# Storing the rows' scale factors in a table in a graph-attention kernel, instead of computing them twice

**Profiler page.** One profiled execution on the slowest core, in us unless ns is written; L12 is line 12 of the kernel. 1 busy time (PEld: TensorE's weight loads), 2 busy tenths in 40 slices (PEclk: granted clock), 3 DMA queues, 4 the chain that ended last, 5 costly groups with the idle time before them and its releaser, 6 DMA issues.

```text
span 2163.7 us, 65797 instructions
## 1 busy us (share of the span) xinstructions
PE 1949.4 (90%) x20917; PEld 1870.4 (86%) x20917; DVE 1872.0 (87%) x5702; ACT 1489.5 (69%) x3684; POOL 1531.0 (71%) x1583
## 2 busy tenths in 40 slices
PE   4758999999999999999999999999999999999996
PEld 4658889999999998999999999989999998899996
DVE  6648888889888988898889998988889888998895
ACT  2336777777777777777777777777777777777774
POOL 1067777777777777777777777777777777777770
PEclk8579999999999999999999999999999999999997
DMA  3443333433333333433334333433433333433331
GB/s 113 138 135 117 114 115 121 122 118 117 118 117 118 117 118 117 119 118 117 118 118 119 117 118 118 118 117 117 118 117 118 117 118 118 119 119 122 121 102 16
DMA packets 156133, 250.93 MB, mean 116 GB/s; under 512 B 51776, under 2 KB 116416, under 8 KB 156096
## 3 DMA queue, kind: packets, MB, share of 16 engines
q1 hardware_dynamic: 105920, 147.62, 22.3%
q0 software_dynamic: 50176, 102.86, 16.5%
HBM read 236.51 MB, written 13.83 MB: 116 GB/s over the span
## 4 chain that ended last, share of the span: by engine, by line
PE 53%; issue 23%; ACT 12%; POOL 6%; DVE 3%; DMA 2%; ACTq 1%; SPq 0%; DVEq 0%; POOLq 0%
PE pag L522 16%; PE pz L499 9%; PE pz L501 9%; PE pz L508 6%; POOL gx L440 5%; ACT mt L712 5%; PE pnd L538 5%; PE pmt L516 3%; ACT zr L650 2%; DMA px<-x_in 2%; PE pch L608 2%; ACT off L662 2%; PE pch L556 1%; ACT rs L659 1%; ACT neg L656 1%
## 5 line engine op out<-in xcount | busy, mean ns | idle before, releaser
L440 POOL DMA_INDIRECT gx<-xl_tab,edg x1568 | 1523.4, 972 | 583.9 <-issue 477.5
L499 PE MATMUL pz<-w_e,ea 128*128 128x128 f32 x3136 | 569.8, 281 | 7.5 <-DMA gx<-xl_tab,edg 7.3
L700 ACT ACTIVATE m<-m 128x1792 f32<-128x1792 bf16 x112 | 393.1, 3510 | 141.6 <-PE pag L522 138.6
L499 PEld LDWEIGHTS pz<-w_e,ea 128*128 128x128 f32 x3136 | 451.6, 192 | 11.9 <-issue 8.1
L501 PE MATMUL pz<-gx,ident 128*128 128x128 f32 x2240 | 435.4, 276 | 0.0
L522 PE MATMUL pag<-msg,m 128*128 128x136 f32 x3136 | 388.1, 282 | 1.8 <-DVE msg L1013 1.8
L522 PEld LDWEIGHTS pag<-msg,m 128*128 128x128 f32 x3136 | 374.6, 191 | 2.2 <-DVE msg L1013 2.1
L839 DVE SCALAR_TENSOR_TENSOR zl<-pz,zr 128x512 f32<-128x512 f32 x336 | 198.7, 592 | 172.2 <-ACT zr L650 172.1
L501 PEld LDWEIGHTS pz<-gx,ident 128*128 128x128 f32 x2240 | 342.4, 193 | 0.0
L508 PE MATMUL pz<-xrw,mt 128*128 128x128 bf16 x4704 | 336.2, 219 | 0.0
L508 PEld LDWEIGHTS pz<-xrw,mt 128*128 128x128 bf16 x4704 | 301.7, 98 | 5.3
(11 more groups left out here) (152 smaller groups left out, 3174.7 us busy)
## 6 DMA issues: line engine op xcount, KB each, us to landing
ea<-ea_t_in SPq DMA_DIRECT2D x112, 896.0 KB, 4.7
gx<-xl_tab,edg POOLq DMA_INDIRECT x1568
xq<-x_in SPq DMA_DIRECT2D x112, 64.0 KB
xw<-x_in SPq DMA_DIRECT2D x112, 64.0 KB
out_rows<-ob SPq DMA_DIRECT2D x112, 64.0 KB
px<-x_in SPq DMA_DIRECT2D x33, 192.0 KB, 2.4
xl_tab<-pf SPq DMA_DIRECT2D x33, 192.0 KB, 1.9
drow<-dst_row_in SPq DMA_DIRECT2D x112, 56.0 KB
```

Source lines behind the costliest of these rows:

```text
L440: pool.indirect_dma_start(out=gx[:, j, c, :], out_offset=None, in_=xl_tab, in_offset=bass.IndirectOffsetOnAxis(ap=edg[:, j, 0, c:c + 1], a ...
L499: pe.matmul(pz[:, q % 2, k], ea[:, (j - 1) % 2, (c0 + k) * P:(c0 + k + 1) * P], w_e[:], start=k == 0, stop=False)
L700: nc.scalar.activation(m32[:, i], m16[:, (j - 1) % UN].rearrange("p n c -> p c n")[:, 0:CH], ACT.Copy).then_inc(a_m32, 1)
```

**Old kernel.**

- median of 3 runs: 2165.68 us (2163.55 to 2165.92)
- the profiled execution: 2165.58 us, span 2163.7 us
- TensorE (PE) busy: 1949.4 us, 90%
- VectorE (DVE) busy: 1872.0 us, 87%
- ScalarE (ACT) busy: 1489.5 us, 69%
- GpSimd (POOL) busy: 1531.0 us, 71%
- DMA, hardware queue of SyncE: 105920 packets, 147.62 MB
- granted TensorE clock: 1.00 of full speed from 300 to 2100 us; 0.67 from 24 to 108 us

**Computes.**

```python
def _layer_norm(x, w):
    mu = x.mean(-1, keepdims=True)
    var = ((x - mu) ** 2).mean(-1, keepdims=True)
    return (x - mu) / jnp.sqrt(var + EPS) * w

h = _layer_norm(x, ln1_w)
xl = (h @ lin_l_w.T + lin_l_b).reshape(n, h_heads, c)
xr = (h @ lin_r_w.T + lin_r_b).reshape(n, h_heads, c)
e = (edge_attr @ lin_edge_w.T).reshape(-1, h_heads, c)
z = leaky_relu(xl[src] + xr[dst] + e, 0.2)
logits = einsum('ehc,hc->eh', z, att)
alpha = softmax of logits over the edges of one dst
attn_out = segment_sum(xl[src] * alpha, dst) + attn_bias
x = x + attn_out
x = x + relu(_layer_norm(x, ln2_w) @ fc_w.T) @ proj_w.T
out = _layernorm(x0 + x)
```

**Modification.** The prologue stores the factors, 384 per batch, in a second DRAM table `rs_tab`, with a store of its own right behind that of the rows. Each item loads its 128 factors with a load of its own right behind that of the rows. The statistics and the aggregate on VectorE, and the logarithm and the exponential on ScalarE, are gone from the items. `rstd` is now a ring of three buffers, so the exponential of the prologue waits for an earlier store, and SyncE waits for the whole table before the first item's loads.

```diff
@@ -61,6 +61,7 @@
 def gnn_kernel(nc, x, ea_t, edges, dst_row, bounds, ln1_w, wlr_t, blr, we_t, att, attn_bias,
                ln2_w, fc_t, proj_t, out):
     xl_tab = nc.dram_tensor("xl_tab", (NP, D), F32, kind="Internal").ap()
+    rs_tab = nc.dram_tensor("rs_tab", (NP, 1), F32, kind="Internal").ap()
 
     with ExitStack() as ctx:
         def sb(name, shape, dt=F32):
@@ -106,7 +107,7 @@
         more_i = sb("more_i", [P, 1], I32)
 
         px = sb("px", [P, UP, NB, D])
-        rstd = sb("rstd", [P, BATCHES * NB])
+        rstd = sb("rstd", [P, UP, NB])
         pst = sb("pst", [P, UP, NB, 6])
         pmv = sb("pmv", [P, UP, NB, 2])
         plv = sb("plv", [P, UP, NB])
@@ -122,10 +123,7 @@
         xw = sb("xw", [P, UN, D])
         xq = sb("xq", [P, 2, D])
         xqt = sb("xqt", [P, P])
-        xq_st = sb("xq_st", [P, 6])
-        xq_mv = sb("xq_mv", [P, 2])
-        xq_ln = sb("xq_ln", [P, 1])
-        xq_rs = sb("xq_rs", [P, 1])
+        xq_rs = sb("xq_rs", [P, 2])
         xv = sb("xv", [P, D])
         xres = sb("xres", [P, D])
         dl = sb("dl", [P, 2, CW], BF16)
@@ -230,8 +228,8 @@
         pe_fc = sem("pe_fc"); pe_agg = sem("pe_agg"); pe_proj = sem("pe_proj")
 
         pe_xt = sem("pe_xt"); pe_xm = sem("pe_xm")
-        a_xt = sem("a_xt"); a_xln = sem("a_xln"); a_xrs = sem("a_xrs"); a_xhi = sem("a_xhi"); a_xmid = sem("a_xmid")
-        v_xst = sem("v_xst"); v_xmv = sem("v_xmv"); v_xv = sem("v_xv"); v_xres = sem("v_xres"); v_xlow = sem("v_xlow")
+        a_xt = sem("a_xt"); a_xhi = sem("a_xhi"); a_xmid = sem("a_xmid")
+        v_xv = sem("v_xv"); v_xres = sem("v_xres"); v_xlow = sem("v_xlow")
         a_runf = sem("a_runf"); a_mt = sem("a_mt"); a_hi = sem("a_hi"); a_relu = sem("a_relu")
         a_m32 = sem("a_m32"); a_hnt = sem("a_hnt")
         a_hid = sem("a_hid"); a_fac = sem("a_fac"); a_exp = sem("a_exp")
@@ -323,6 +321,7 @@
 
             xb = x.rearrange("(t s p j) d -> t s p j d", s=UP, p=P, j=NB)
             xlb = xl_tab.rearrange("(t s p j) d -> t s p j d", s=UP, p=P, j=NB)
+            rsb = rs_tab.rearrange("(t s p j) o -> t s p (j o)", s=UP, p=P, j=NB)
 
             def load_rows(t, s):
 
@@ -335,6 +334,7 @@
                     sp.wait_ge(p_add, b - 3)
                     alone(sp, sp_passed)
                     sp.dma_start(xlb[bass.ds(at, 1), k].rearrange("a p j d -> (a p) j d"), pf[:, k]).then_inc(xl_stored[k], 16)
+                    sp.dma_start(rsb[bass.ds(at, 1), k].rearrange("a p j -> (a p) j"), rstd[:, k]).then_inc(xl_stored[k], 16)
                 if lo <= 0 < hi:
                     if not (isinstance(b, int) and b < UP):
                         sp.wait_ge(p_tr, b - (UP - 1))
@@ -353,6 +353,9 @@
             sp.wait_ge(tables, 1)
             for w in range(UN):
                 load_edges(w, w)
+
+            for s in range(UP):
+                sp.wait_ge(xl_stored[s], 32 * (BATCHES // UP))
 
             def step(w, j, r, lo, hi):
 
@@ -371,10 +374,11 @@
                     if not (isinstance(w, int) and w < 2):
                         sp.wait_ge(pe_xt, done(w, 2))
                         alone(sp, sp_passed)
-                        sp.wait_ge(v_xst, done(w, 2))
+                        sp.wait_ge(v_xv, done(w, 2))
                         alone(sp, sp_passed)
                     base = sp.value_load(item_i[0:1, 1, bass.ds(w, 1)], min_val=0, max_val=N)
                     sp.dma_start(xq[:, s], x[bass.ds(base, P), :]).then_inc(xq_loaded[s], 16)
+                    sp.dma_start(xq_rs[:, s:s + 1], rs_tab[bass.ds(base, P), :]).then_inc(xq_loaded[s], 16)
                 if lo <= 1 < hi:
                     s = (j - 1) % 2
                     if not (isinstance(w, int) and w < 3):
@@ -428,7 +432,7 @@
 
 
             for s in range(UP):
-                pool.wait_ge(xl_stored[s], 16 * (BATCHES // UP))
+                pool.wait_ge(xl_stored[s], 32 * (BATCHES // UP))
 
             def gathers(w, j, r):
                 pool.wait_ge(idx_loaded[j], in_slot(r, j, 0, UN, 32))
@@ -545,7 +549,7 @@
                     z_start(w, j, r, 1)
                     z_end(w, j, 1)
                 if p:
-                    pe.wait_ge(xq_loaded[j % 2], in_slot(r, j, 0, 2, 16))
+                    pe.wait_ge(xq_loaded[j % 2], in_slot(r, j, 0, 2, 32))
                     if isinstance(w, int) and w in (1, 2):
                         pe.wait_ge(v_xv, done(w, 1))
                     elif c:
@@ -634,7 +638,9 @@
                     act.wait_ge(p_stats, NB * b)
                     nc.scalar.activation(plv[:, k], pmv[:, k, :, 1], ACT.Ln, bias=eps_t[:]).then_inc(p_ln, 1)
                     act.wait_ge(p_ln, b)
-                    nc.scalar.activation(rstd[:, bass.ds((b - 1) * NB, NB)], plv[:, k], ACT.Exp, scale=-0.5).then_inc(p_rstd, 1)
+                    if not (isinstance(b, int) and b < UP + 1):
+                        act.wait_ge(xl_stored[k], (t + (s - 1) // UP) * 32)
+                    nc.scalar.activation(rstd[:, k], plv[:, k], ACT.Exp, scale=-0.5).then_inc(p_rstd, 1)
 
             batches(xl_step, act, 2)
             act.wait_ge(consts, 11)
@@ -681,10 +687,6 @@
                     if not (isinstance(w, int) and w < 1):
                         act.wait_ge(pe_xm, done(w, 1))
                     nc.scalar.activation(xqt[:], xt_ps, ACT.Copy).then_inc(a_xt, 1)
-                    act.wait_ge(v_xmv, done(w, 0))
-                    nc.scalar.activation(xq_ln[:], xq_mv[:, 1:2], ACT.Ln, bias=eps_t[:]).then_inc(a_xln, 1)
-                    act.wait_ge(a_xln, done(w, 0))
-                    nc.scalar.activation(xq_rs[:], xq_ln[:], ACT.Exp, scale=-0.5).then_inc(a_xrs, 1)
                 if b:
                     act.wait_ge(v_vlast, done(w, 2))
                     nc.scalar.activation(vs[:, (j - 2) % UN, :, 0:H], vlast[:], ACT.Copy).then_inc(a_hi, 1)
@@ -795,7 +797,7 @@
                 k = (s - 2) % UP
                 dve.wait_ge(p_mm, b - 1)
                 for n in range(NB):
-                    ins = V.scalar_tensor_tensor(pf[:, k, n], p_out[k][:, n], rstd[:, bass.ds((b - 2) * NB + n, 1)],
+                    ins = V.scalar_tensor_tensor(pf[:, k, n], p_out[k][:, n], rstd[:, k, n:n + 1],
                                                  b_lr[:, 0:D], ALU.mult, ALU.add)
                 ins.then_inc(p_add, 1)
 
@@ -815,7 +817,7 @@
                         V.bn_aggr(pmv[:, s, n], pst[:, s, n]).then_inc(p_stats, 1)
                 if lo <= 2 < hi:
                     if not (isinstance(b, int) and b < UP + 2):
-                        dve.wait_ge(xl_stored[(s - 2) % UP], (t + (s - 2) // UP) * 16)
+                        dve.wait_ge(xl_stored[(s - 2) % UP], (t + (s - 2) // UP) * 32)
                     dve.wait_ge(p_rstd, b - 1)
                     scaled_rows(b, s)
 
@@ -856,9 +858,6 @@
                 p, a, b, c, d = (lo <= k < hi for k in range(5))
                 n, v, u, y = j % 2, (j - 2) % 2, (j - 3) % 2, (j - 4) % 2
                 xu = (j - 3) % UN
-                if p:
-                    dve.wait_ge(xq_loaded[n], in_slot(r, j, 0, 2, 16))
-                    V.bn_stats(xq_st[:], xq[:, n]).then_inc(v_xst, 1)
                 if b:
 
                     dve.wait_ge(pe_lt, done(w, 2))
@@ -867,10 +866,6 @@
                                          ALU.add, ALU.max).then_inc(v_scan, 1)
                 if a:
                     leaky(w, 0)
-                if p:
-                    dve.wait_ge(v_xst, done(w, 0))
-                    alone(dve, dve_passed)
-                    V.bn_aggr(xq_mv[:], xq_st[:]).then_inc(v_xmv, 1)
                 if c:
                     dve.wait_ge(xw_loaded[xu], in_slot(r, j, 3, UN, 16))
                     V.tensor_tensor(xab[:], xw[:, xu], a_bias[:], ALU.add)
@@ -930,9 +925,9 @@
                     dve.wait_ge(v_x1, done(w, 3))
                     V.bn_stats(st2[:, 0], x1[:, u]).then_inc(v_st, 1)
                 if p:
-                    dve.wait_ge(a_xrs, done(w, 0))
+                    dve.wait_ge(xq_loaded[n], in_slot(r, j, 0, 2, 32))
                     dve.wait_ge(pe_xm, done(w, 0))
-                    V.scalar_tensor_tensor(xv[:], xm_ps, xq_rs[:], b_lr[:, D:2 * D], ALU.mult, ALU.add).then_inc(v_xv, 1)
+                    V.scalar_tensor_tensor(xv[:], xm_ps, xq_rs[:, n:n + 1], b_lr[:, D:2 * D], ALU.mult, ALU.add).then_inc(v_xv, 1)
                 if a:
                     leaky(w, 2)
                 if c:
```

**Predicted.** It took the bound to be a loop of 17.85 us per item: ScalarE's one-hot widening, normalisation, flips, then TensorE up to the aggregation. 2165.7 - 17 (items) + 9 (prologue) gave about 2158 us, between 2147 and 2172.

**Outcome.** The kernel now needs 3.2% more time.

| | before | after |
|---|---|---|
| median | 2165.8 us (2163.55 to 2167.33, 4 runs) | 2232.84 us (2226.21 to 2245.68, 4 runs) |
| the profiled execution's span | 2163.7 us | 2243.9 us |
| VectorE (DVE) busy | 1872.0 us | 1856.2 us |
| ScalarE (ACT) busy | 1489.5 us | 1444.5 us |
| GpSimd (POOL) busy | 1531.0 us | 1569.5 us |

The changed kernel is slower: the ratio is 1.0318, with a 95% interval of 1.0268 to 1.0367. ScalarE lost 45 us of work and VectorE 16, and neither made the kernel shorter. The two spans differ by 80.2 us (the profiled execution after is the longest of its four, 13 us above their median). The starts and ends of the gathers divide them: 42.8 us are lost before the first gather, 38.7 between the first and the last (2000.8 to 2039.5), and the drain behind is 1.3 shorter.

A forecast was written before the change was run, and what follows sets the result against it.

The forecast's parts named there:

- The gain in the items: Item loop: without the statistics ahead of VectorE's scan, TensorE's wait goes, 0.14 to 0.18 us per item, 15 to 19 us.
- the gathers follow: Item loop: GpSimd's gathers never wait for a buffer, need only about 14 x 1.25 us, so they don't set the pace.
- The term of the prologue: Prologue: a second store ahead of the next row load costs about 9 us in all, packets included.
- Its part for the issue of a second store: Prologue, SyncE: about 0.42 us per issue with overhead, met about once per two of 33 batches, 7 us.
- The part for the 12-byte packets: Prologue queues: 128 packets of 12 bytes ahead of the row load cost "some more" than the 7 us, about 9 in all.
- The prediction's own way to a slower kernel: Packets hold row loads back 0.5 us or more, gathers' landing eats half the loop's gain: 2175 us; slower at 0.23.
- Two activations per item: Items, ScalarE: removing them only lengthens its 1.3 us wait for the aggregation (129.2 us over 101 items).
- a TensorE wait saved at the row vector: Item loop: the earlier row vector removes 0.28 us per item, swallowed by the later wait for flipped one-hots (88.2 us).
- The added load per item: Items: the load of the factors has many microseconds of slack.

**Why the prediction was wrong.**

**Cause of the outcome.** The change costs 67 us in two separate places. 42 us are in the prologue: with the changed prologue and the old items the kernel took 2206.4 us against 2164.4. About 21 us are in the items: with the changed items and the old prologue it took 2187.9 us, 2184.3 without the longest of five executions. The rest of 4 us is within the spread of these kernels. In the prologue, 128 written packets of 12 bytes stand in the queue ahead of each row load and make it land in 4.4 us instead of 2.4. In the items, taking 0.29 us of statistics from VectorE moved its comparison `m` (the one-hot rows of an item's edges, 1.08 us) so that it holds one of GpSimd's 14 gathers of most items (some 90 of 112) by up to 0.97 us. With the statistics and their aggregate put back, and the rest of the changed items kept, the kernel took 2162.2 us; with two small operations moved ahead of `m` instead, 2146.5. So the gathers had become what the end waits for: in the changed kernel GpSimd has 65% of the chain of work that ended last, where it had 6%.

**The gain in the items was sized rightly, but does not come by itself.** The prediction took 15 to 19 us from TensorE's wait for VectorE's scan, which the removed statistics had held up. The wait is indeed gone: from 300 to 2100 us it was 18.4 us before, and none is listed after. With two small VectorE operations moved ahead of `m`, and nothing else altered in the changed items, the kernel with the old prologue took 2146.5 us, 18.7 less than the 2165.2 of the kernel before; an item took 17.63 us instead of 17.85. TensorE's other two long waits, for the row vector and for the flipped one-hots, came to 115.4 us there and to 115.8 before, so it is the scan's wait that was gained; what moving the two operations gave of itself was not taken apart.

**The step that failed first: "the gathers follow".** The prediction held GpSimd for slack, since its gathers never wait for a buffer and need about 14 x 1.25 = 17.5 us per item. But the trace before had one gather per item of about 1.3 us where the others have 0.94. It is the sign of a hold by `zl<-zl,zr`, a VectorE operation of 0.69 us that adds a scaled tile to another: in 105 of the 112 items a gather started within it and ended 0.81 to 0.82 us after it. With `m` it is the same: of the gathers that started 0.1 to 0.7 us after the start of `m`, 63 of 63 were longer in the trace after and 7 of 7 before; of 103 that started 0.2 to 0.3 us ahead of it before, none. The messages `msg` (2.02 us, one input in PSUM) and the reduction `lg` (0.95 and 1.20 us, a single input) lengthened none of the some 200 gathers that each met in either trace. Both operations that hold have two inputs in SBUF. With 0.36 us of such holds the gathers of the kernel before took 17.85 us per item, TensorE took as long, without a wait for a gather in its list from 300 to 2100 us, and the two ran in step. In every trace an item's gathers took 17.48 us plus their holds, and where TensorE's cycle was shorter, at 17.63 us, the holds were so too, 0.15 us. A reading that fits, but was not tested: TensorE sets the cycle, and the hold grows when VectorE comes later, until the gathers go at the same pace. The lost 0.29 us brought `m` onto the start of a gather, an item's holds then ranged from 0 to 2.1 us (18.2 us per item on average), and TensorE waited for gathered rows.

The Trainium skill's page "SBUF — State Buffer", sections "SBUF: two separate sides" and "Who interferes with whom", says that VectorE and GpSimd share a port pair under an exclusive lock, that the one that starts first keeps it for its whole instruction, and that a VectorE instruction with two SBUF inputs contends with a GpSimd instruction that reads SBUF, while one with at most one SBUF input, outside VectorE's two-port modes, doesn't. The traces agree on the inputs and on VectorE's side of the order: with two inputs in SBUF the operation that is under way holds the gather, with one in PSUM it doesn't. They don't show the other side: in the kernel before, 103 comparisons `m` started 0.2 to 0.3 us into a gather, and they took 1.09 us, no longer than where no gather was under way. The page also tells of a probe in which `tensor_tensor` did not stall a DMA issued from GpSimd; here it does, by up to 0.97 us, for gathers that take their row numbers from SBUF, and the measurement decides.

**The term of the prologue was too small: 9 us, measured 42.** Its part for the issue of a second store, 7 us, was right: with the same number of stores and packets, but of 512 bytes, the first gather started 7.0 us later than before. The part for the 12-byte packets, put at about 2 us in all, is 37 us. A small packet is cheap in its own record (9 ns); but the row load behind them lands about 2 us later, and VectorE waits for such a load once in two of the 33 batches: a pair of batches took 8.0 us where it took 5.6. The prediction's own way to a slower kernel had the packets hold the loads back by 0.5 us or more, together with gathers that eat half of the gain, and reached 2175 us, still 58 us too low.

The Trainium skill's page "DMA: Bandwidth & Descriptors", section "Specifications", says that transfers under 512 bytes make the DMA engine read, modify and write. The pair of runs agrees in where the cost lies (512 bytes: none; 12 bytes: 2 us per load); that this is the mechanism behind the late load was not tested, nor whether it is the size alone or that neighbouring 12-byte packets write into the same stretch of memory.

**ScalarE was judged rightly in effect, not in place.** Two activations per item, 45 us in all, were forecast only to lengthen its wait for TensorE's aggregation. With the statistics back on VectorE but the activations left out, the kernel took 2162.2 us, 2 us less than before. It was another wait that grew: that for VectorE's small result `vlast`, from 0.3 to 0.7 us per item (28.8 to 71.2 us in all), while that for the aggregation stayed (129.2 and 127.7). The forecast that a TensorE wait saved at the row vector would come back at the flipped one-hots held in the changed kernel: the one fell from 27.6 to 5.3 us, the other rose from 88.2 to 105.8.

**The added load per item was judged rightly**: a load of the same size and number of packets is in that run at 2162.2 us, at no cost.

**What to carry to other kernels.**

An engine that seems to follow at nearly the same period as the bottleneck is one to look at first: compare its shortest and longest instances of one instruction, and what the other engines run when the long ones occur. Where GpSimd issues gathers beside VectorE, the long VectorE operations with both inputs in SBUF belong right behind a gather's start (0.2 to 0.3 us behind it, 103 of 103 cost nothing); after any change to VectorE's order or work this has to be looked at again. Here moving two small operations was worth about 38 us. A per-row scalar written to DRAM in 12-byte packets is not nearly free: price it by what stands behind it in the queue, put it behind the loads that are waited for, or keep it on the chip (neither of the last two was tried here).

**What the runs showed of the hardware that was not expected.**

- A gather of 128 rows issued by GpSimd takes 0.94 us and 0.30 us to the next; if VectorE is well within `m` or `zl<-zl,zr`, operations with two SBUF inputs, when it starts, it ends 0.81 to 0.83 us after that operation in nearly all cases and is up to 1.91 us long. A short one can do it too: in the kernel with the two operations moved, `x<-attn,xab` (0.28 us, both inputs in SBUF) lengthened 107 gathers by 0.1 us each.
- Written packets of 12 bytes (128 of them) delay a 192 KB load issued behind them on the same queue from 2.4 to 4.4 us, and the rows' stores from 1.9 to 3.2 us; 128 written packets of 512 bytes delay neither.
- Where `m` lay on the gathers, the executions of a kernel were 0.9 and 1.6% apart; with `m` between them 0.1% (2145.15 to 2147.64 us).
